# The order of the sums over keys, the projections and the turnings in the cross attention of a transformer chain

**Trace summary.** How to read it: one execution, slowest core, us unless ns; L and a number is a source line. 1 busy time by engine, 2 the same in 40 slices (tenths; PEclk the granted TensorE clock), 3 DMA queues, 4 the chain that set the end, 5 groups by cost and what they waited for, 6 DMA issues and landing times. The chain is left out here.

```text
span 5398.4 us, 161458 instructions
## 1 busy us (share of the span) xinstructions
PE 4386.2 (81%) x65198; PEld 2565.7 (48%) x65198; DVE 3911.3 (72%) x7518; ACT 2993.9 (55%) x6599; POOL 1914.3 (35%) x2292
## 2 busy tenths in 40 slices
PE   4565999999977465699999998778784899999997
PEld 2332555555544242455555554346552455555553
DVE  2667888888854476788888886444345888888885
ACT  1221777777752121377777776234342577777775
POOL 1103333333301211655565551000003655565550
PEclk6557999999987556799999999778896899999999
DMA  1212444444410120444444441046201444444441
GB/s 32 39 30 59 103 107 112 105 101 101 101 26 2 33 42 11 100 93 91 101 95 101 93 91 40 6 116 175 79 1 32 100 94 90 101 95 99 89 90 34
DMA packets 417658, 406.29 MB, mean 75 GB/s; under 512 B 164532, under 2 KB 334388, under 8 KB 416664
## 3 DMA queue, kind: packets, MB, share of 16 engines
q1 hardware_dynamic: 416920, 395.97, 32.6%
HBM read 131.28 MB, written 2.25 MB: 25 GB/s over the span
## 5 line engine op out<-in xcount | busy, mean ns | idle before, releaser
L1264 DVE TRANSPOSE_TENSOR_REDUCE cross_block_max<-cross_psum 128x25 f32<-128x800 f32 x2304 | 2268.1, 1005 | 395.2 <-PE cross_psum L1072 355.6
L1204 ACT ACTIVATE cross_prob<-cross_psum 128x400 f32<-128x400 f32 x4608 | 2065.4, 501 | 451.3 <-PE cross_psum L1116 278.9
L1128 PE MATMUL cross_psum<-cross_prob,cross_v_and_ones 128*32 128x200 f32 x18432 | 1274.2, 347 | 75.4 <-DVEq L556 68.1
L1072 PE MATMUL cross_psum<-cross_q_packed,cross_k_packed 64*128 64x100 bf16 x18432 | 830.7, 209 | 127.2 <-DVE cross_block_max L1264 116.9
L1072 PEld LDWEIGHTS cross_psum<-cross_q_packed,cross_k_packed 64*128 64x128 bf16 x18432 | 480.6, 95 | 921.8 <-DVE cross_block_max L1264 484.5
L1116 PE MATMUL cross_psum<-cross_q_packed,cross_k_packed 64*128 64x100 bf16 x18432 | 818.9, 205 | 56.1 <-ACT cross_prob L1204 37.0
L1116 PEld LDWEIGHTS cross_psum<-cross_q_packed,cross_k_packed 64*128 64x128 bf16 x18432 | 544.8, 94 | 171.2 <-ACT cross_prob L1204 81.0
L1018 POOL CAST cross_k_part<-cross_k_rest 128x512 bf16<-128x512 f32 x288 | 176.2, 612 | 1255.6 <-ACT cross_k_rest L1177 1255.6
L1128 PEld LDWEIGHTS cross_psum<-cross_prob,cross_v_and_ones 128*32 128x32 f32 x18432 | 366.4, 108 | 275.9 <-DVEq L556 77.4
L1095 PE MATMUL cross_psum<-cross_ctx_channels,cross_w 128*128 128x512 f32 x576 | 341.3, 677 | 37.7 <-DMA cross_ctx_channels<-in_ctx_t 25.9
L748 ACT ACTIVATE self_prob<-self_psum 100x800 f32<-100x800 f32 x128 | 105.4, 836 | 458.1 <-PE self_psum L719 458.1
(11 more groups left out here) (210 smaller groups left out, 5112.0 us busy)
## 6 DMA issues: line engine op xcount, KB each, us to landing
cross_k_packed<-cross_k_part SPq DMA_DIRECT2D x576, 384.0 KB
cross_ctx_tokens<-in_ctx_n SPq DMA_DIRECT2D x64, 704.0 KB, 4.6
attend_ctx_channels<-in_ctx_t SPq DMA_DIRECT2D x32, 722.0 KB, 8.3
cross_ctx_channels<-in_ctx_t SPq DMA_DIRECT2D x32, 704.0 KB, 5.3
attend_ctx_tokens<-in_ctx_n SPq DMA_DIRECT2D x32, 665.5 KB
cross_q_packed<-cross_q_part SPq DMA_DIRECT2D x576, 25.0 KB
self_q_packed<-self_q_part SPq DMA_DIRECT2D x192, 50.0 KB
self_k_packed<-self_k_part SPq DMA_DIRECT2D x192, 50.0 KB
```

The costliest lines, as they stand in the source:

```text
L1072: mm = pe.matmul(flat[:, o:o + TOK], kx[rn][rows, pr, k0:k0 + P], qx[rn][rows, pr, :], start=True, stop=True, tile_position=(a * SLOT, 0))
L1128: mm = pe.matmul(ps[32 * j:32 * j + 32, SUM, half_ * 2 * TOK:(half_ + 1) * 2 * TOK], v[rv][:, c0:c0 + 32], prob[:, k % PROBS, :, j * TOK:( ...
L1204: act.activation(prob[:, k % PROBS, a, :], ps[:, bank_of("S", u, a, r), 0:GT], ACT.Exp, scale=ISQ).then_inc(prob_ready, 1)
L1264: dve.tensor_reduce(bmax[:, u, :], flat[:, base:base + 2 * GT].rearrange("p (k i) -> p k i", i=32), AX.X, ALU.max, apply_transpose=True).t ...
```

**Old kernel.**

- median time: 5410.63 us
- profiled execution: its own time: 5400.56 us
- profiled execution: span of the trace: 5398.4 us
- TensorE (PE) busy in the span: 4386.2 us (81%)
- VectorE (DVE) busy: 3911.3 us (72%)
- ScalarE (ACT) busy: 2993.9 us (55%)
- GpSimd (POOL) busy: 1914.3 us (35%)
- from 700 to 1500 us (cross attention of layer 0): PE, DVE, ACT busy: 778.21, 697.77, 609.27 us of 800
- from 2200 to 3300 us (layer 1): PE, DVE, ACT busy: 1005.48, 973.87, 791.31 us of 1100

**Computes.**

```python
kv = ctx @ W_kv + b_kv            # layers 1 and 3: ctx normalised first
k, v = jnp.split(kv, 2, axis=-1)
scores = jnp.einsum('bqhd,bkhd->bhqk', qh, kh) / jnp.sqrt(d)   # d = 8, 16 heads, 100 queries, 1444 keys
attn = jax.nn.softmax(scores, axis=-1)
out = jnp.einsum('bhqk,bkhd->bqhd', attn, vh)
```

**Modification.** In odd steps `values` is called for two units, one right after the other; in even steps it is not called. Projections of keys stand in steps 0, 2 and 4 (0, 1 and 2 before), turnings in steps 18, 20 and 22 (21, 22 and 23 before); projections of values stay in steps 10, 12 and 14. The sums that are formed stay the same.

```diff
-            T_AT = (21, 22, 23) if normed else ()
-            K_AT = (0, 1, 2)
+            T_AT = (18, 20, 22) if normed else ()
+            K_AT = (0, 2, 4)
             V_AT = (10, 12, 14)
...
                                 if exists("S", u, b):
                                     scores(u)
                                 us = (u - LATE) % NU
-                                if us < 2 and prev:
-                                    values(b - 1, (r + 2) % 3, NU - 2 + us)
-                                elif us >= 2 and exists("S", u, b):
+                                if us == 1 and prev:
+                                    for k in (NU - 2, NU - 1):
+                                        values(b - 1, (r + 2) % 3, k)
+                                elif us % 2 == 1 and us > 1 and exists("S", u, b):
                                     bb, rv = (b, r) if u >= LATE else (b - 1, (r + 2) % 3)
-                                    values(bb, rv, us - 2)
+                                    for k in (us - 3, us - 2):
+                                        values(bb, rv, k)
```

**Outcome.** The edit cost 4.9% of the run time.

The changed kernel takes 5670.85 us, median of four executions (5661.92 to 5682.19), against 5411.43 us for the kernel before beside it: a ratio of 1.0486, with an interval of 1.047 to 1.0502. It is slower by 259 us, where 360 were forecast. The profiled execution spans 5677.6 us, 279.2 more than before.

The account below looks back on a forecast made before the run. It took a plain step as bound by the wait on the ring of three banks, not quite TensorE. Pair losses less give-back, 32 x (3.7 + 3.8 + 3.8) = 360 us, gave 5770 us, between 5650 and 5870.

Parts of the forecast that it names:

- the loop of 1.04 us: Ring of three banks, scores to scores: 0.28 scores, 0.50 one exponential, about 0.26 hand-overs; said to set a plain step.
- TensorE's own 0.96: TensorE's own work in a plain step before the change, 0.28 + 0.48 + 0.20 us; the rest of 1.04 a wait.
- the side from even to odd scores: Step left without values: TensorE has 0.28 + 0.20 us of work, the loop still asks 1.04, some 0.56 idle.
- the turn of the maxima: Once a period: claimed to fall into the new idle time, part of the 0.6 and 0.8 us taken off.
- the second sum of a pair: Second values from odd to even scores: put at 0.40 us, under the first's 0.48, making that side 1.36.
- every plain pair: Two steps without projection or turning: claimed to become 2.40 us instead of 2.08, a loss of 0.32 each.
- all that was given back: Turn of the maxima in idle time and VectorE's delays shrinking: 0.6 us (layer 0) and 0.8 taken off a period.
- 3.7, 3.8 and 3.8: Forecast growth of a period in us for layers 0, 1 and 3, after what is given back; times 32 batches, 360.
- 4.3: Layer 0 period loss before give-back, us: 6 pairs with projections or turnings at 0.40, 6 plain at 0.32.
- 4.6: Period loss in the other layers before give-back, us: 9 pairs with projections or turnings at 0.40, 3 plain at 0.32.

**Why the direction was right and the size too large.**

**The main cause** of the 259 us is a wait for a PSUM bank. The scores of a unit may be written only when the first half of the exponentials of the unit before has left its bank; from scores to scores this loop takes 1.03 us in the changed kernel, of which one exponential is 0.50. Before the change a sum over keys stood in that time in every step. After it, from even to odd scores, TensorE has only maxima to do, and waits for the rest: its waits of scores on exponentials went from 37.0 us to 557.0. With the same pairs of sums set ahead of the scores of their step, so that they fill that time, the kernel took 5453.5 us instead of 5670.9; with exponentials of half the columns (336 instead of 501 ns) 5511.7 us. With the pairs kept and the projections and turnings back in their old places it took 5613.8 us: the pairs alone cost 206 us. With the sums back in every step and only the new places kept it took 5424.2, so the new places cost 17 us alone, and 57 on top of the pairs.

Point by point:

- The prediction said that a plain step is set by the loop of 1.04 us and not by TensorE's own 0.96, and that the side from even to odd scores would keep 1.04 with about 0.56 us idle. In a plain pair it measured 1.03 us, with a wait of 0.51: right there.
- It took the loop as the same in every pair. But ScalarE empties the bank of a projection or turning ahead of the exponentials of that step, and the side from even to odd scores behind it is longer: averaged over 26 periods 1.14 us behind a projection of keys, and behind a turning 1.13 in layer 1 and 1.31 in layer 3, where emptying takes 777 ns instead of 597. With projections and turnings in every second step more pairs have such a side. This term stood at nothing; with the turn of the maxima below it is about 0.3, 0.5 and 0.9 us a period in layers 0, 1 and 3.
- It put the second sum of a pair at 0.40 us. It is 0.34: both take 0.82 us in the timeline and one alone took 0.48. This is the first mis-sized term: 12 pairs of 0.06 us in 31 periods of three layers are 67 us of the forecast.
- It took every plain pair as 2.08 us before the change and let all of them lose 0.32. The typical one lost 0.25. But in the kernel before, most periods of layer 0 have a step among 14 to 21 that is 0.2 to 3 us longer than the rest. Of 32 us of waits of TensorE that the profile lists from 520 to 1550 us, 17.4 end with "issue", that is, with nothing that the profile shows:

```profile
PE cross_psum L1116 <- issue: 7.6, 6, 2.4
PE cross_psum L1072 <- issue: 6.3, 8, 1.1
...
PE cross_psum L1128 <- issue: 3.5, 4, 2.2
```

  In the changed kernel such waits come to 0.3 us from 520 to 1640. Averaged over 26 periods of layer 0, the eight steps from 14 to 22 took 9.55 us before and 9.52 after, so four pairs of twelve lost nothing on average. The stops had cost about 1.1 us a period; why they came, and why they are gone, stays open. In layer 1 values waited about 1.1 us a period for VectorE before and do not wait now, and the delay of the maxima between the scores of steps 16 and 17 fell from 1.2 to 0.5 us. The prediction had allowed 0.6 and 0.8 us a period for all that was given back; it was about 1.1, 1.7 and 1.8 in layers 0, 1 and 3. This is the second mis-sized term.
- It counted on the turn of the maxima, in step 1, to fall into the new idle time. It doesn't: it uses a bank of the same ring and waits 0.37 us for the eviction of the keys projected in step 0. That pair takes 3.94 us, against 3.49 for the next pair with a key projection, so the turn costs 0.45 us a period; it cost 0.36 before.
- A period grew by 2.6, 2.3 and 2.7 us in layers 0, 1 and 3, where 3.7, 3.8 and 3.8 were forecast: 236 us in the traces instead of 360 by the sum. With the second sum at its measured size, the measured give-back and the longer sides, the sum for layer 0 comes to 4.3 - 0.7 - 1.1 + 0.3 = 2.8 us, for layer 1 to 4.6 - 0.7 - 1.7 + 0.5 = 2.7, for layer 3 to 4.6 - 0.7 - 1.8 + 0.9 = 3.0. In the 26 periods measured here they grew by 2.7, 2.5 and 2.8.
- Another 43 us, which the prediction didn't have, arise outside those 31 periods, 37 of them where the last batch of each layer is finished and TensorE runs at half its clock. The errors partly cancel. The measured time lies near the lower end of the stated range, and that it lies inside is partly luck: without these 43 us it would be about 5628 us, below 5650.

The Trainium skill, on its page "Perfetto Trace Analysis", section "Matmuls", asks that independent groups of matmuls rotate through PSUM banks, so that one group is emptied while the next is computed. The traces here agree, with 37.0 us of waits before the change and 557.0 after it, and show the condition behind it: with three banks and two for each unit, the rotation hides the emptying only as long as other work of TensorE lasts as long as the rest of the loop, 1.03 us less scores and maxima.

**What to carry to other kernels.**

Between two writes that share a ring of buffers lies a loop: write, hand over, empty, hand back. Work that doesn't use the ring is worth most between those writes; before it is gathered into larger groups to save switching, the shortest side that is left should be compared with the loop, here 0.47 us of TensorE's work against 1.03. Work that uses the ring fills that time badly: a turning there left a side of 1.43 us where TensorE's own work is 1.06, since it takes a bank and lets the next scores wait for both exponentials. A busy share of 97% for TensorE hid that loop before, so it must be read from the start-to-start times in the timeline, and the loss of a step counts only where no other engine had been holding that step already.

**What was not expected of the hardware.**

At the end of each layer only scores and sums of the last batch are left (the drain). In the changed kernel TensorE's clock falls there. The windows of 30 us in the three drains of the kernel before: busy us and instructions of PE, PEld, DVE, ACT and POOL, then the granted clock and the DMA.

```profile
1558.00:1588.00 30.00, 15.87 (x304) 7.43 (x304) 3.38 (x7) 16.43 (x37) 0.11 (x1) 0.90 0.01 2
3345.00:3375.00 30.00, 16.91 (x280) 7.28 (x280) 3.38 (x7) 15.27 (x34) 0.00 (x0) 0.81 0.01 1
5338.00:5368.00 30.00, 17.90 (x302) 7.75 (x296) 3.38 (x7) 16.17 (x36) 0.00 (x0) 0.82 0.01 2
```

The same of the kernel after:

```profile
1640.00:1670.00 30.00, 23.41 (x308) 11.84 (x312) 2.53 (x5) 17.17 (x39) 0.00 (x0) 0.50 0.01 1
3510.00:3540.00 30.00, 22.78 (x300) 11.29 (x296) 0.83 (x3) 16.77 (x38) 0.00 (x0) 0.50 0.01 2
5608.00:5638.00 30.00, 22.72 (x303) 11.41 (x300) 0.58 (x2) 17.05 (x38) 0.00 (x0) 0.50 0.01 1
```

The work is the same in kind and about the same in amount; the granted clock is 0.50, the level of 1.2 GHz, instead of 0.81 to 0.90. The timeline of the first of these windows shows what it costs:

```profile
1655.68 0.52 PE L1116 MATMUL cross_psum<-cross_q_packed,cross_k_packed 64*128 64x100 bf16 x8 [0.69 <-ACT cross_prob L1206]
1656.13 1.56 PE L1128 MATMUL cross_psum<-cross_prob,cross_v_and_ones 128*32 128x200 f32 x16
1657.63 0.52 PE L1116 MATMUL cross_psum<-cross_q_packed,cross_k_packed 64*128 64x100 bf16 x8
1658.83 0.51 PE L1116 MATMUL cross_psum<-cross_q_packed,cross_k_packed 64*128 64x100 bf16 x8 [0.69 <-ACT cross_prob L1206]
```

Two sums take 1.50 us from start to start, 0.82 in the full pipeline, and a pair of steps 3.15 us. In the drain of the kernel before a step mostly took 1.04 us, two of them 2.08. From the last turn of the maxima to the last sum the three drains take 36.9, 39.2 and 38.5 us in the kernel before and 50.1, 50.4 and 50.9 in the changed one, 37 us more in all. In the first of them the maxima end at 1621.5 us; from there TensorE was idle for 0.51, 0.27, 0.69, 0.27 and 0.69 us between its groups, and the scores that took 0.36 us at 1626.32 took 0.52 at 1627.36. In the kernel before, the idle stretches in the windows above were most often 0.21 us, none over 0.61. With the pairs set ahead of the scores of their step, the clock in the drains was 0.50 too.

It doesn't always come with the pairs. With the pairs and exponentials of half the columns, the first two drains ran at 0.50 and the third at full clock:

```profile
5451.00:5481.00 30.00, 21.94 (x486) 12.88 (x483) 3.91 (x10) 16.98 (x60) 0.00 (x0) 1.00 0.01 2
```

Its three drains take 48.0, 48.0 and 31.7 us, so the clock alone is worth about 16 us in a drain of that kernel. Why it held in the third stays open.

The Trainium skill, page "TensorE: Matmul & The Clock Gate", section "A second HAM failure mode: psum-queue depth-cycling", tells of a kernel in which short idle stretches between groups of matmuls, as they cycle through PSUM banks, came often enough that the clock swung between its two levels. These drains agree in that no idle stretch in the three windows at 0.50 is longer than 1.1 us; but here the clock stays low through a drain, where in the kernel before it swings (0.81 to 0.90 on average).
